# Dispatches of a mixture of experts: no clearing between GpSimd's dispatches of the third part of the tokens

## The diff under test

The clearing after a dispatch is made in the first two parts only; the sixteen dispatches of the third part follow each other with nothing between them.

```diff
                 for p, (first, end) in enumerate(PARTS[:OPEN]):
                     routed(e, p)
                     for r in range(2 * first, 2 * end):
                         dispatch(e, r // 2, r % 2)
-                        breath()
+                        if p < OPEN - 1:
+                            breath()
```

## The program it belongs to

```python
h = _layernorm(x) * (1 + cb) + sb
score = relu(xf @ rw1 + rb1) @ rw2 + rb2
_, topi = jax.lax.top_k(score, 2)
mask = zeros(score.shape, bool).at[arange(T)[:, None], topi].set(True)
gate = softmax(where(mask, score, -inf))
for e in range(8):
    out = out + gate[:, e:e+1] * (relu(xf @ W1[e] + b1[e]) @ W2[e] + b2[e])
x = x + gb * out
```

## Baseline

| | before |
|---|---|
| time, median of 3 | 479.77 us (478.93 to 480.4) |
| the profiled execution's own time | 479.87 us |
| its span in the profile | 478.1 us |
| TensorE busy | 422.9 us (88%) |
| VectorE busy | 367.5 us (77%) |
| ScalarE busy | 347.1 us (73%) |
| GpSimd busy | 334.4 us (70%) |
| chain that ended last, `xs` dispatches (L1654) | 7% |
| chain that ended last, clearings (L1698) | 2% |
| clearings, 128x240 | 32, median 313 ns, from 274.1 to 321.8 us |

### Profiler output for the unedited kernel

How to read it: one execution, slowest core, us unless ns; L and a number is a source line. 1 busy time by engine, 2 the same in 40 slices (tenths; PEclk the granted TensorE clock), 3 DMA queues, 4 the chain that set the end, 5 groups by cost and what they waited for, 6 DMA issues and landing times.

```text
span 478.1 us, 15780 instructions
## 1 busy us (share of the span) xinstructions
PE 422.9 (88%) x5267; PEld 335.9 (70%) x5267; DVE 367.5 (77%) x1040; ACT 347.1 (73%) x1513; POOL 334.4 (70%) x490
## 2 busy tenths in 40 slices
PE   7898888889888898888888999798999949999976
PEld 6465666666666666666665544497999949999976
DVE  6776999999999999999995676745879514455875
ACT  3676999999999999999996665354566727666750
POOL 6987674555568866787774288887777777776560
PEclk9999999999999999999998999979999979999998
DMA  8452000000000040003006011314443132328536
GB/s 231 125 172 69 12 14 13 14 13 10 14 14 13 13 117 17 12 14 101 10 8 205 6 44 51 101 50 126 119 128 93 54 113 83 99 63 268 163 101 176
DMA packets 61514, 36.48 MB, mean 76 GB/s; under 512 B 25806, under 2 KB 57334, under 8 KB 61306
## 3 DMA queue, kind: packets, MB, share of 16 engines
q1 hardware_dynamic: 54682, 25.24, 20.2%
q0 software_dynamic: 4352, 9.45, 5.9%
q10 hardware_dynamic: 2400, 0.79, 0.7%
HBM read 20.56 MB, written 14.88 MB: 74 GB/s over the span
## 4 chain that ended last, share of the span: by engine, by line
PE 34%; ACT 23%; issue 14%; DVE 13%; POOL 12%; DMA 2%; POOLq 0%; SPq 0%; DVEq 0%; ACTq 0%
ACT pr L1034 23%; PE pAm L2021 12%; DVE nmax L1101 9%; POOL xs L1654 7%; PE pScm L2029 6%; PE pSpm L2029 5%; POOL unread L1698 2%; DVE oT L947 2%; PE pm L767 1%; PE pV L761 1%; PE pQ L754 1%; DVE stat L1358 1%; POOL hn L351 1%; DMA xs<-h_all,pos_i 1%; PE pK L749 1%
## 5 line engine op out<-in xcount | busy, mean ns | idle before, releaser
L1034 ACT ACTIVATE pr<-pS,nmax 128x136 f32<-128x136 f32 x512 | 185.0, 380 | 13.5 <-DVE nmax L1101 13.3
L1770 ACT ACTIVATE act<-pAm,w1t 128x128 f32<-128x128 f32 x288 | 82.0, 369 | 59.8 <-PE pAm L2021 56.9
L1034 ACT ACTIVATION_READ_ACCUMULATOR pr<-pS,nmax 128x1 f32 x512 | 108.6, 212 | 0.0
L1063 PE MATMUL pS<-kT,qbd 64*128 64x136 f32 x1024 | 93.9, 302 | 1.5 <-ACT pr L1034 1.2
L1689 POOL DMA_INDIRECT y_scr<-ys,si x72 | 71.8, 998 | 28.2 <-issue 14.7
L1101 DVE TENSOR_REDUCE nmax<-pS 128x4 f32<-128x544 f32 x128 | 87.7, 685 | 2.1 <-PE pS L1067 1.4
L1109 DVE STREAM_TRANSPOSE prT<-pr 128x640 f32<-128x640 f32 x96 | 81.1, 845 | 8.7 <-ACT pr L1034 0.2
L2021 PE MATMUL pAm<-hgT,w1t 128*128 128x128 f32 x576 | 80.0, 285 | 2.9 <-DVE hgT L1884 2.3
L1063 PEld LDWEIGHTS pS<-kT,qbd 64*128 64x128 f32 x1024 | 68.3, 186 | 14.5 <-ACT pr L1034 1.1
L2021 PEld LDWEIGHTS pAm<-hgT,w1t 128*128 128x128 f32 x576 | 73.9, 201 | 3.3 <-issue 3.3
L1654 POOL DMA_INDIRECT xs<-h_all,pos_i x64 | 64.4, 1007 | 15.4 <-issue 11.8
(11 more groups left out here) (293 smaller groups left out, 679.4 us busy)
## 6 DMA issues: line engine op xcount, KB each, us to landing
hg<-xs SPq DMA_DIRECT2D x72, 72.0 KB
vbd<-v_scr SPq DMA_DIRECT2D x132, 16.0 KB, 1.7
v_scr<-h_all SPq DMA_DIRECT2D x8, 256.0 KB, 2.4
h_all<-y_scr SPq DMA_DIRECT2D x8, 256.0 KB, 4.7
x_all<-in_L_attn_x SPq DMA_DIRECT2D x3, 512.0 KB, 6.3
w_all<-in_L_ffn_W SPq DMA_DIRECT2D x2, 768.0 KB, 5.0
w_all<-in_L_ffn_W SPq DMA_DIRECT2D x3, 512.0 KB, 5.4
y_scr<-ys,si POOLq DMA_INDIRECT x72, 2.4
```

Of the source, the lines that this page charges most:

```text
L1034: e.activation(pr[:, n, to:to + SPAN], scored(j, gi)[:, lo:lo + SPAN], ACT.Exp, bias=nmax[:, k:k + 1], scale=-1.0, accum_out=rs[u][:, k:k ...
L1063: e.matmul(scored(j, gi)[:, n * BANK + f * SPAN:n * BANK + (f + 1) * SPAN], qbd[j % RING][of_head, 2 * gi + f, :], kT[of_head, first:first ...
L1770: e.activation(ac(u)[:, k, :], pU[u % W][:, k, :], ACT.Relu, bias=w1t[u // 2 % 4][:, u % 2, FF + D + k:FF + D + k + 1]).then_inc(a_up.sem, 1)
```

## Expected

The prediction took GpSimd's stream to bound the kernel: sixteen clearings save 16 x 0.18 = 2.9 us, a wait for tile 5's up product lets 2.1 us pass, so 479.77 - 2.1 = 477.7 us, 8 in 10 between 475.9 and 479.4.

## Measured

New time over old: 0.995, so faster.

| | before | changed |
|---|---|---|
| median of 33 runs | 480.12 us (477.30 to 482.01) | 477.91 us (474.33 to 479.73) |
| the profiled execution's own time | 479.87 us | 475.62 us |
| its span | 478.1 us | 473.8 us |
| clearings (L1698) | 32 | 16 |

The ratio is 0.995 with a 95% interval of 0.9937 to 0.9963: 1.8 to 3.0 us faster, by medians 2.2 us.

What follows compares the result with a forecast made beforehand.

Steps and rivals of the forecast that it cites:

- GpSimd is the limit in this stretch: From the third part's first dispatch to the last at 384.30, GpSimd never idles beyond issue; that last ends TensorE's longest wait.
- The saving of 16 x 0.18 = 2.9 us on GpSimd: Third part: sixteen dispatches without clearings step 1.27 us instead of 1.45 us, saving 2.9 us on GpSimd's path.
- The wait for tile 5's up product cuts the saving: Fourth part's first dispatch waits for TensorE's product running 319.84 to 320.90, so only 2.1 of 2.9 us passes.
- The start of that dispatch at about 321.0: Fourth part's first dispatch, at 323.05 before, can start no earlier than about 321.0, 2.1 us earlier.
- The shift reaches the end whole: After the long wait TensorE is nearly full, so the 2.1 us shift reaches the end: 479.77 to 477.7 us.
- The 1.50 us wait for the second list adds nothing: TensorE's wait before 326.87 goes too, but only brings it sooner to the long wait, adding nothing to the end.
- Dispatches that hold each other up, about 485.7 us: Rival: back-to-back dispatches take 1.52 us each, sixteen cost 5.9 us more, kernel about 485.7 us; slower had 0.09.
- 2.1 us: Forecast shift of the fourth part's first dispatch, the last dispatch, TensorE's restart and the kernel's end.
- the cap: Limit on GpSimd's gain at the fourth part's first dispatch: waiting for tile 5's up product lets 2.1 us through.

## Afterwards

### Why the prediction was right

It had 477.7 us (475.9 to 479.4), faster at 0.68; measured were 477.91 us against 480.12, ratio 0.995 (0.9937 to 0.9963). **The main cause:** GpSimd works without a pause from the third part's first dispatch to its last one near 384 us; the last dispatch's landing ends TensorE's 6 us wait: TensorE restarts 5.17 us after that dispatch starts in the kernel before, 5.21 us in the changed one, and between 5.2 and 5.4 us in the four other kernels that were run. The sixteen clearings were steps of that chain. Without them, in the profiled executions, TensorE restarts 89.07 us after the third part's first dispatch instead of 91.68. When ten clearings were put behind the third part's dispatches instead of between them, the kernel took 479.65 us, ratio 0.9989 (0.9968 to 1.0011): the gain comes from the chain's length, wherever in it the clearings stand.

Point by point:

- **GpSimd is the limit in this stretch: right.** With the clearings kept and one scatter, a step of 1.27 us, taken out of the way of the last dispatch, TensorE restarted 1.2 us sooner and the median was 478.65 us; the interval of that run's ratio (0.9951 to 1.0002) leaves the time itself open. The chain view alone could mislead here: it names VectorE's work ahead of the last dispatch. The steady step of 1.27 us from dispatch to scatter to dispatch says that GpSimd simply came late.
- **The saving of 16 x 0.18 = 2.9 us on GpSimd: too small.** From the third part's first dispatch to the first operation behind its last step, it went from 24.40 us (297.79 to 322.19) to 20.46 (297.22 to 317.68), 3.94 us. The sum used one typical step of 1.45 us; the mean step was 24.40/16 = 1.525. The difference lies in a few long clearings and dispatches: three clearings of 0.52 to 0.53 us, and dispatches of up to 1.15 us. One such clearing in GpSimd's timeline of the kernel before:

```profile
314.62 0.97 POOL L1654 DMA_INDIRECT xs<-h_all,pos_i  x1 [0.17 <-issue]
315.59 0.53 POOL L1698 MEMSET unread<- 128x240 f32 x1
```

  and VectorE's timeline at the same time:

```profile
315.26 0.62 DVE L1879 COPY w1t<-w_all 128x644 f32 x1
```

  It took 0.53 us instead of 0.31 and overlapped a VectorE copy. So did the two others of the sixteen; all three began while a copy ran and ended 0.22 to 0.24 us behind the copy's end. The Trainium skill, "SBUF — State Buffer", section "SBUF: two separate sides", says that GpSimd and VectorE in its two-port modes take a shared port pair in turn; the trace agrees with that in these three clearings, without showing the port itself. The Trainium skill's "Perfetto Trace Analysis", section "GPSIMD Engine Instruction", advises timing GpSimd by start-to-start spacing and not by reported durations; here the spacing of all sixteen steps gives 3.94 us. The durations themselves did not mislead: 0.97 + 0.31 + 0.17 is the spacing of that one step (319.19 to 320.64). What failed was to let one step stand for sixteen.
- **The wait for tile 5's up product cuts the saving: right, and it binds.** In the changed kernel the fourth part's first dispatch waited 1.72 us for it. With the fourth part's waits set one tile later the kernel took 479.70 us, most of the gain gone; set one tile sooner it took 476.65 us, with an interval that overlaps the changed kernel's.
- **The start of that dispatch at about 321.0: two errors that partly cancel.** The prediction let it start 0.1 us behind the product's end. The changed kernel shows 0.81 us, and so does the kernel with the waits one tile later: in the changed kernel the product ended at 319.05 (317.99 + 1.06) and the dispatch began at 319.86. Against that the product itself came 1.85 us earlier than before (317.99 against 319.84). Some 0.57 us of this lay ahead of the change's place, and about 1.0 us was the clock: TensorE's first two up products took 2.52 us where they had taken 3.75, and the product behind them gave 0.2 us back. The last 0.29 us is an effect of the clearings that the prediction did not have: the three VectorE copies just ahead of TensorE's first up product took 1.64 us where GpSimd cleared between its dispatches, and 1.35 us where it did not, as VectorE's timeline of the kernel before shows:

```profile
308.23 1.64 DVE L1879 COPY w1t<-w_all 128x644 f32 x3 [0.34 <-issue]
```

  and that of the changed kernel:

```profile
307.66 1.35 DVE L1880 COPY w1t<-w_all 128x644 f32 x3 [0.34 <-issue]
```

  All six kernels fall in with this (1.64 us twice with clearings there, 1.34 to 1.37 us four times without). That 2.1 us came so close to the 2.2 us of the medians is therefore in part luck: the cap moves with TensorE's clock. In the two kernels without these clearings whose first two up products took 3.75 us, the product of tile 5 ended 22.65 and 22.97 us after the third part's first dispatch; in the changed kernel's execution it was 21.83. With 0.81 us added, an estimate of the gain at the wait is 1.5 to 1.8 us at that slow start, against the 2.6 us of the profiled execution.
- **The shift reaches the end whole: agrees with the medians, but is not shown closer than the clock allows.** In the two profiled executions the restart is 3.18 us earlier and TensorE's last wait for a scatter ends 4.05 us earlier (462.64 against 466.69). The 0.87 us between are again the clock, after the long wait, and not the change: in the kernel with the waits one tile sooner, which lacks the same clearings, the first four products behind the restart took as long as in the kernel before (5.86 and 5.73 us, against 4.86 in the changed kernel). The stretches of the kernel before (PE, PEld, DVE, ACT and POOL busy with instructions, granted clock, DMA share, GB/s):

```profile
386.00:390.00 4.00, 0.53 (x3) 0.53 (x4) 0.00 (x0) 0.00 (x0) 3.08 (x4) 0.71 0.35 99
390.00:395.00 5.00, 5.00 (x27) 5.00 (x27) 1.09 (x4) 1.43 (x5) 3.78 (x5) 0.55 0.57 163
```

  and the same of the changed kernel:

```profile
386.00:390.00 4.00, 3.71 (x20) 3.71 (x21) 1.14 (x4) 1.21 (x5) 2.92 (x4) 0.57 0.59 160
390.00:395.00 5.00, 5.00 (x48) 5.00 (x47) 1.96 (x6) 3.29 (x12) 3.91 (x4) 1.00 0.36 104
```

  Both restart after about 6 us of idling near half clock, the 1.2 GHz level; the changed kernel's execution returned to full clock a little sooner. Over all six kernels the stretch from the restart to the end of the profiled execution's time was 89.3 to 91.0 us, in no order with the restart, so a single execution tells the gain to no better than about 1 us. So one profile's difference of 4.3 us is about 2.6 us of GpSimd's chain with the clock's help at the wait, 0.57 us from before its place, and 0.87 us of clock behind it; the rest, about 0.25 us, is at the very end.
- **The 1.50 us wait for the second list adds nothing: right.** In the kernel with the clearings put behind the third part, the second list came 2.8 us sooner after the third part's first dispatch, and the time was 479.65 us all the same; TensorE lost 1.6 us of it before the long wait, at a lower granted clock, and waited 1.3 us longer there (7.33 us).
- **Dispatches that hold each other up, about 485.7 us: did not happen.** The third part's dispatches kept a step of 20.46/16 = 1.28 us with nothing between them.

### What to carry to other kernels

An engine that is never the busiest can still be a chain without a gap; look at the start-to-start steps of its instructions up to the transfer that ends the longest wait elsewhere. Whatever shortens that chain pays only up to the next wait on it, so find that wait and price what it lets through. And when one profile shows twice the gain of the medians, compare the stations of both executions from the point where the change begins, and set the clock's part aside. Where the wait is for TensorE, its clock moves the cap, so give the cap a range.

### What the runs showed of the hardware

- Between two indirect DMAs on GpSimd 0.30 us went by, with a wait between them or not; behind a 0.31 us clearing only 0.17 us went by. Taking a clearing away thus saves less than its 0.48 us of duration and gap: 3.94 us for sixteen, 0.25 us each.
- From the modelled end of a TensorE product to the start of a GpSimd dispatch that the profile shows released by it, 0.81 us passed in two kernels (319.05 to 319.86; 323.17 to 323.98); in a third (318.89 to 319.70) it was the same, though the profile names another releaser.
- The first two up products of the expert stage, behind 2.0 to 2.3 us of idling, took 3.75 us in four executions, 2.52 us in the changed kernel's and 2.02 us with the clearings put behind the third part. From 310 to 314 us the granted clock was 0.50 (1.2 GHz) in the kernel before, 0.62 in the changed kernel and 1.00 (2.4 GHz) in that last one. Where a GpSimd wait for a product behind them binds, TensorE's clock moves GpSimd's chain as well.
- Clearings on GpSimd and copies on VectorE lengthened each other: a clearing of 0.31 us took 0.53 us when it began during a copy, and three copies that took 1.34 to 1.37 us alone took 1.64 us with clearings beside them.
